# Attention in two layers on one core: the normalisation of x and the addition of expert rows change their place in VectorE's step

## The chip, the cores and the metric

The kernel runs on one core of one Trainium2 chip. The metric is device time in microseconds (us) of one execution. The engines are called PE (TensorE), DVE (VectorE), ACT (ScalarE), POOL (GpSimd) and SP (SyncE, which only issues DMAs here). All five run their own instruction streams; a stream waits for another only at a semaphore.

## The reference, cut to what matters

Two layers act on x, of shape (4, 1024, 256). Each adds a gated cross-attention to 77 context tokens with 16 heads, and then a gated feed-forward part:

```python
for layer in (0, 1):
    xn = layernorm(x)                      # layer 1 also multiplies by ln_gamma and adds ln_beta
    s = q(xn) @ k(context).T * scale       # 16 heads, 77 keys each
    x = x + tanh(g_xattn[layer]) * (softmax(s) @ v(context) @ W_o + b_o)
    x = x + tanh(g_ffn[layer]) * ffn[layer](layernorm(x))
# ffn[0]: 8 experts, the top 2 of each token, weighted; ffn[1]: low rank, 256-64-1024-64-256
```

The weight matrices around the scores and the values are folded per batch before each attention, so that a tile of 128 tokens needs one product for its scores (128 x 1232) and one for its values (1232 x 256). The result of the experts of layer 0 lies in device memory, one row per token and chosen expert (`ys`), and is added to x only while the attention of layer 1 runs: x += weight0 * row0 + weight1 * row1.

## The kernel before, in words

The program is a row of blocks: setup and folding, attention of layer 0, gating, experts, folding of layer 1, attention of layer 1, the low-rank feed-forward part. In the profiled execution the attention of layer 0 lies between about 50 and 305 us, the experts between 420 and 850, the attention of layer 1 between about 900 and 1235.

`attention(...)` is written once and used for both layers. x has 32 tiles of 128 tokens. The work is a software pipeline over steps s: each engine has a function `step(s, par, pair)` in which it does a different stage of several tiles, always in the same written order; the order of the instructions on an engine is that written order, and the semaphores tie the engines together. `drive` unrolls the first and last steps and runs the rest in a loop of four steps. In one step the engines do:

- DVE, in this order: the two additions of expert rows to tile s+4 with `xn` of tile s+3 between them (`add_expert`, L482; `xn`, L494, a tensor_scalar that subtracts the mean and multiplies by the reciprocal root; the additions in layer 1 alone), the low half of the probabilities of tile s-2 (`plo`, L502), the residual of tile s-3 (L512), the statistics of tile s+4 (L515, L523), the row maxima of tile s+1 (L468) and their scaling (`nmax`, L475), the sum of the exponentials of tile s (L529), the third maximum, the reciprocal of that sum (L536), the third scaling (L475, 128x4) and the low half of the transposed x of tile s+2 (L542).
- ACT: 16 exponentials of tile s (L563), in layer 0 the splitting of a piece of expert weights (L835, L836), the high half of the probabilities (L571) and of the transposed x (L577).
- PE: the scores of tile s+1 in three parts (L643), the transposes of the probabilities of tile s-1 (L660) between the second and the third, the transposes of x of tile s+2 (L669), 30 products with the values of tile s-2 (L678).
- POOL: in layer 1 the index of tile s+5 (L588); the bias added to tile s+3 (L605), in layer 1 with gamma before it (L604) and beta at the end (L610); in layer 1 two gathers of the expert rows of tile s+5 (L592, indirect DMAs whose descriptors POOL makes); eps and power for the reciprocal root of tile s+4 (L615, L617); in layer 0 the low half of the expert weights (`w1_lo`, L841); the normalisation of the probabilities of tile s by the reciprocal (L623, 128x1232).

There is one buffer for the gathered rows, so the index of a tile waits (`comb_done`) until both rows of the tile before it have been added.

Of the kernel before, what the change touches and what calls it, by code (L numbers as in the profile page):

```python
# [12 lines left out]
P = 128  # L13
# [9 lines left out]
def flamingo_kernel(nc, a, out):  # L23
# [36 lines left out]
    with ctx:  # L60
        def sb(name, shape, dt=F32):
            return ctx.enter_context(nc.sbuf_tensor(name, shape, dt))

        def sem(name):
            return ctx.enter_context(nc.semaphore(name))

# [39 lines left out]
        topw = sb("topw", [P, 2, T])  # L106
        idx_now = sb("idx_now", [P, 2], I32)
        idx_ring = sb("idx_ring", [P, 2, 2], I32)
# [268 lines left out]
        def attention(name, before, pieces, Gof, layer, softmax_scale, ln_eps, affine, combine,  # L377
# [30 lines left out]
            if combine:  # L408
                idx_done = sem(name + "_idx")
                got = [sem(name + "_rows_0"), sem(name + "_rows_1")]  # L410
                comb_a = sem(name + "_first_expert_added")
                comb_done = sem(name + "_experts_added")
# [39 lines left out]
            with nc.Block() as block:  # L452
# [10 lines left out]
                def _(dve):  # L463
# [13 lines left out]

                    def add_expert(t, k):
                        dve.wait_ge(got[k], 16 * (t + 1))
                        if k:  # L480
                            dve.wait_ge(comb_a, t + 1)
                        nc.vector.scalar_tensor_tensor(  # L482
                            out=tile(t), in0=yrows[:, k, :], scalar=topw[:, k, bass.ds(t, 1)],
                            in1=tile(t), op0=ALU.mult, op1=ALU.add).then_inc(comb_done if k else comb_a, 1)

                    def step(s, par, pair):
                        odd = 1 - par
                        if combine and ok(s + 4):
                            add_expert(s + 4, 0)
                        if ok(s + 3):  # L490
                            t = s + 3
                            dve.wait_ge(rstd_done, t + 1)
                            wait(dve, tx_done, t - 1)
                            nc.vector.tensor_scalar(xnb[:, odd, :], tile(t), mv[:, odd, 0:1], rstd[:, odd, 0:1],  # L494
                                                    ALU.subtract, ALU.mult).then_inc(xn_done, 1)
                        if combine and ok(s + 4):
                            add_expert(s + 4, 1)
                            dve.wait_ge(comb_done, s + 5)
                        if ok(s - 2):
# [43 lines left out]
                    def early(k):  # L543
                        if layer == 0 and k == 0:
                            dve.wait_ge(s_x, 16 * B)
                        step(FIRST + k, (FIRST + k) % 2, 0)
                    vector_before(dve, early)
# [36 lines left out]
                def _(pool):  # L584
                    def index(t):

                        wait(pool, comb_done, t)
                        nc.gpsimd.tensor_copy(idx_now[:], pos[:, :, bass.ds(t, 1)].rearrange("p a b -> p (a b)")).then_inc(idx_done, 1)  # L588

                    def gather(t):  # L590
                        for k in range(2):
                            nc.gpsimd.indirect_dma_start(yrows[:, k, :], None, ys, bass.IndirectOffsetOnAxis(  # L592
                                ap=idx_now[:, k:k + 1], axis=0)).then_inc(got[k], 16)

                    def step(s, par, pair):
                        odd = 1 - par
                        if combine and ok(s + 5):
                            index(s + 5)
                            pool.wait_ge(idx_done, s + 6)
                        if ok(s + 3):  # L600
                            t = s + 3
                            pool.wait_ge(xn_done, t + 1)
                            if affine:
                                nc.gpsimd.tensor_tensor(xnb[:, odd, :], xnb[:, odd, :], ln_gamma, ALU.mult).then_inc(xin_done, 1)  # L604
                            nc.gpsimd.tensor_tensor(tile(t), tile(t), b_row[:], ALU.add).then_inc(bias_done, 1)  # L605
                        if combine and ok(s + 5):
                            gather(s + 5)
                        if affine and ok(s + 3):
                            pool.wait_ge(xin_done, 2 * (s + 3) + 1)
                            nc.gpsimd.tensor_tensor(xnb[:, odd, :], xnb[:, odd, :], ln_beta, ALU.add).then_inc(xin_done, 1)  # L610
                        if ok(s + 4):
                            t = s + 4
                            pool.wait_ge(stats_done, t + 1)
                            wait(pool, xn_done, t - 1)
                            nc.gpsimd.tensor_tensor(rstd[:, par, 1:2], mv[:, par, 1:2], ln_eps, ALU.add).then_inc(eps_done, 1)  # L615
                            pool.wait_ge(eps_done, t + 1)
                            nc.gpsimd.tensor_tensor(rstd[:, par, 0:1], rstd[:, par, 1:2], minus_half, ALU.pow).then_inc(rstd_done, 1)  # L617
                        if layer == 0 and ok(s):
                            w1_lo(pool, s)
                        if ok(s):  # L620
                            pool.wait_ge(rec_done, s + 1)
                            z = S[:, par, 0:HK].rearrange("p (h k) -> p h k", k=SK)
                            nc.gpsimd.tensor_tensor(z, z, srec[:, par, :].unsqueeze(2).to_broadcast([P, H, SK]),  # L623
                                                    ALU.mult).then_inc(nrm_done, 1)
                    def early(k):
                        step(FIRST + k, (FIRST + k) % 2, 0)
                    done = gpsimd_before(pool, early)
                    tail, rest = gpsimd_after(pool)
                    drive(pool, step, FIRST + done, tail)
                    rest()  # L630

# [539 lines left out]
        def experts():  # L1171
            with nc.Block() as block:
# [15 lines left out]
                def _(pool):  # L1188
# [437 lines left out]
        def low_rank_ffn():  # L1626
# [183 lines left out]
            def tensor(pe):  # L1810
# [77 lines left out]
                def rest():  # L1888
# [18 lines left out]
        attention("xattn1", fold_layer1(), pieces1, lambda part, b, c: G1[:, part, b, c, :], 2,  # L1907
                  1.0 / (HD1 ** 0.5 * AS), eps2, True, True, low_rank_ffn())


# [22 lines left out]
```

## Time and profile before

| | |
|---|---|
| time of 3 runs, us | 1362.62, 1364.75 (median), 1366.09 |
| span of the profiled execution, us | 1361.1 |
| own time of the profiled execution | not recorded; the median run lies 3.65 us above that span |
| PE busy | 1137.2 us, 84% |
| DVE busy | 1025.4 us, 75% |
| ACT busy | 666.2 us, 49% |
| POOL busy | 634.2 us, 47% |

The span runs from the first to the last instruction. The busy shares are means over stages that differ: in the experts PE is busy nearly throughout, in the two attentions DVE is. So the profile is read here stage by stage, and within an attention step by step: the distance between two instructions of one line, a fixed number of steps apart, is the length of a step.

In the timeline view a row gives the start, the duration, the engine, the line, the operation and the operands, and in square brackets the time for which the engine stood idle before it with what ended that idle time. A duration runs from the issue to the end, so an instruction that is held up while it runs shows as a long one and not as idle time.

### The profile page before, as it was taken

What the parts mean: (1) busy time and instruction counts of PE and PEld (TensorE: products, weight loads), DVE (VectorE), ACT (ScalarE), POOL (GpSimd) and SP (SyncE); (2) the same over time, 40 slices, a digit from 0 to 9 for tenths busy, and PEclk for the clock granted to TensorE, in tenths of its full rate; (3) what the DMA queues carried; (4) which work ended last, traced back from release to release, by engine and by line L of the source; (5) the groups of instructions that cost most, each with busy time, mean ns of one, the idle gap of its engine ahead of it and who ended that gap; (6) DMA issues with size and microseconds to landing.
All of it is one profiled execution on the core that took longest, in us unless ns stands there. A gap on an engine that the chain in (4) does not pass through costs nothing. (4 is left out here: it accounts for less than half of the span.)

```text
span 1361.1 us, 29482 instructions
## 1 busy us (share of the span) xinstructions
PE 1137.2 (84%) x8900; PEld 903.5 (66%) x8901; DVE 1025.4 (75%) x1803; ACT 666.2 (49%) x1798; POOL 634.2 (47%) x688
## 2 busy tenths in 40 slices
PE   6688878887217999999999999995888898977777
PEld 4466666674116988888988888792666666654333
DVE  4899999979794555555555555367999999977997
ACT  2587777765722232332322332344555555545665
POOL 4666656647732111111122111137888888754540
PEclk9799999997657999999999999998999999988999
DMA  4240000007302211111111121221110111000001
GB/s 160 97 152 1 0 1 0 1 1 249 123 0 81 81 49 46 46 53 48 46 46 50 48 48 47 89 59 31 33 32 24 31 32 32 16 1 1 32 31 62
DMA packets 51179, 67.34 MB, mean 49 GB/s; under 512 B 6708, under 2 KB 41648, under 8 KB 50993
## 3 DMA queue, kind: packets, MB, share of 16 engines
q1 hardware_dynamic: 44209, 47.69, 10.8%
q0 software_dynamic: 6912, 18.88, 5.1%
q8 instruction: 35, 0.57, 0.2%
q14 instruction: 23, 0.19, 0.0%
HBM read 47.95 MB, written 18.61 MB: 49 GB/s over the span
## 5 line engine op out<-in xcount | busy, mean ns | idle before, releaser
L1285 ACT ACTIVATE work<-banks,b_cols 128x256 f32<-128x256 f32 x312 | 131.0, 471 | 299.7 <-PE banks L1223 299.7
L563 ACT ACTIVATE work<-banks,nmax 128x77 f32<-128x77 f32 x1024 | 229.0, 391 | 2.3 <-DVE nmax L475 2.2
L1223 PE MATMUL banks<-work,region_a 128*128 128x256 f16 x1872 | 225.6, 274 | 0.9 <-DVE work L1296 0.9
L1238 PE MATMUL banks<-region_b,work 128*128 x1872 | 223.3, 273 | 0.0
L678 PE MATMUL banks<-region_b,work 128*128 128x256 f16 x1920 | 221.2, 273 | 1.9 <-DVE x_res L512 1.9
L678 PEld LDWEIGHTS banks<-region_b,work 128*128 128x128 f16 x1920 | 188.4, 98 | 24.3 <-DVE work L502 1.5
L1223 PEld LDWEIGHTS banks<-work,region_a 128*128 x1872 | 183.9, 98 | 23.8 <-issue 1.2
L1238 PEld LDWEIGHTS banks<-region_b,work 128*128 128x128 f16 x1872 | 181.5, 98 | 20.3
L1303 DVE CAST work<-work 128x512 f16<-128x512 f32 x156 | 66.3, 425 | 151.4 <-ACT work L1285 151.4
L571 ACT ACTIVATE work<-banks 128x1280 f16<-128x1280 f32 x64 | 79.3, 1239 | 179.2 <-PE banks L660 178.9
L1190 POOL COPY idx_ring<-slot_token 128x2 int32 (+1 forms) x41 | 7.5, 184 | 333.6 <-PE banks L1212 307.0
L623 POOL TENSOR_TENSOR work<-work,srec 128x1232 f32<-128x1232 f32 x64 | 146.4, 2288 | 26.6 <-DVE srec L536 24.3
L660 PE MATMUL banks<-ident,work 128*128 128x128 f32 x640 | 86.0, 283 | 70.9 <-DVE work L502 69.9
L660 PEld LDWEIGHTS banks<-ident,work 128*128 128x128 f32 x640 | 72.4, 145 | 93.0 <-issue 72.4
L643 PE MATMUL banks<-region_a,work 128*128 128x462 f16 (+1 forms) x576 | 117.1, 351 | 14.2 <-DVE work L542 9.2
L1305 DVE TENSOR_TENSOR work<-work 128x512 f16<-128x512 f32 x156 | 108.0, 693 | 5.4
L468 DVE TENSOR_REDUCE smax<-banks 128x6 f32<-128x462 f32 (+1 forms) x192 | 105.0, 572 | 3.2 <-PE banks L643 2.9
L494 DVE TENSOR_SCALAR work<-x_res,mv,rstd 128x256 f32 (+1 forms) x64 | 103.1, 1611 | 4.6 <-POOL rstd L617 3.4
L502 DVE SCALAR_TENSOR_TENSOR work<-banks,work 128x1280 f16<-128x1280 f32 x64 | 95.0, 1484 | 5.8 <-ACT work L571 3.9
L643 PEld LDWEIGHTS banks<-region_a,work 128*128 128x128 f16 x576 | 57.5, 101 | 56.9 <-DVE work L542 14.4
L529 DVE TENSOR_REDUCE ssum<-work 128x16 f32<-128x1232 f32 x64 | 91.7, 1433 | 1.6 <-ACT work L563 1.6
L1197 POOL DMA_INDIRECT work<-xs,idx_ring x80 | 78.2, 978 | 30.7 <-issue 30.7
(219 smaller groups left out, 1811.7 us busy)
## 6 DMA issues: line engine op xcount, KB each, us to landing
ys<-work SPq DMA_DIRECT2D x39, 256.0 KB, 2.1
region_a<-in_L_ffn_W SPq DMA_DIRECT2D x31, 256.0 KB, 2.9
region_b<-in_L_ffn_W SPq DMA_DIRECT2D x7, 1024.0 KB, 8.3
x_res<-in_x SPq DMA_DIRECT2D x4, 1024.0 KB, 11.2
xs<-region_b SPq DMA_DIRECT2D x8, 512.0 KB, 3.7
out<-x_res SPq DMA_DIRECT2D x8, 512.0 KB, 2.9
wkv_early<-in_L_xattn_w_kv SPq DMA_DIRECT2D x6, 256.0 KB, 3.4
work<-xs,idx_ring POOLq DMA_INDIRECT x80, 2.8
```

The costliest lines, as they stand in the source:

```text
L468: nc.vector.tensor_reduce(smax[:, par, h0:h0 + n], pS[:, b, 0:n * SK].rearrange("p (h k) -> p h k", h=n), AX, ALU.max).then_inc(max_done, 1)
L494: nc.vector.tensor_scalar(xnb[:, odd, :], tile(t), mv[:, odd, 0:1], rstd[:, odd, 0:1], ALU.subtract, ALU.mult).then_inc(xn_done, 1)
L502: nc.vector.scalar_tensor_tensor(out=PT[:, par, 1].rearrange("p j n -> p (j n)"), in0=pT, scalar=PS, in1=PT[:, par, 0].rearrange("p j n -> ...
L563: nc.scalar.activation(S[:, par, h * SK:(h + 1) * SK], pS[:, b, at:at + SK], ACT.Exp, bias=nmax[:, par, h:h + 1], scale=softmax_scale).the ...
L623: nc.gpsimd.tensor_tensor(z, z, srec[:, par, :].unsqueeze(2).to_broadcast([P, H, SK]), ALU.mult).then_inc(nrm_done, 1)
L643: last = nc.tensor.matmul(banks[:, 1 + bank, o0:o1], xT[:, par, px, cc, :], Gof(pg, batch, cc)[:, g0:g0 + o1 - o0], start=(n == 0), stop=( ...
L660: last = nc.tensor.transpose(pT[:, j * P:(j + 1) * P], S[:, odd, j * P:(j + 1) * P], ident[:])
L678: last = nc.tensor.matmul(pO, PT[:, par, pp, j, :], VW[:, pv, b2, j, :], start=(n == 0), stop=(n == 3 * J - 1))
L1223: last = nc.tensor.matmul(banks[:, b, (f % 2) * TT:(f % 2) * TT + TT], wA[:, bass.ds(e, 1), o:o + P].rearrange("p a m -> p (a m)"), xgT[:, ...
L1238: last = nc.tensor.matmul(pY[:, s, :], hh[:, b, ph, k, s * P:(s + 1) * P], wB[:, bass.ds(e, 1), o:o + D].rearrange("p a m -> p (a m)"), st ...
L1285: nc.scalar.activation(hf[:, b % 2, k * TT:(k + 1) * TT], banks[:, b, k * TT:(k + 1) * TT], ACT.Gelu, bias=b1f[:, bass.ds(e * FC + (2 * b ...
L1305: nc.vector.tensor_tensor(h_lo, hf[:, b % 2, :], h_hi, ALU.subtract).then_inc(s_lo, 1)
```

## The change

In both attentions DVE's `xn` of tile s+3, and in layer 1 the two additions, leave the start of a step and come behind the third maximum, ahead of the reciprocal. The additions are now for tile s+5 and not s+4. On POOL the bias (with gamma and beta) goes from the start of a step to its end, behind the normalisation; the gathers are for tile s+6 and stand between the eps and the power of the reciprocal root; POOL starts one step earlier in layer 1. The gathered rows have two buffers, the second in a part of the key and value weights that is no longer needed by then, and the index has two as well; the index of tile t now waits for the sums of tile t-2 and no longer of tile t-1. There are two semaphores more, and those of layer 0's attention are cleared on POOL at the end of the experts, to be used again.

```diff
-                got = [sem(name + "_rows_0"), sem(name + "_rows_1")]
+                got = [[sem(name + f"_rows_{q}_{k}") for k in range(2)] for q in range(2)]
...
                     def step(s, par, pair):            # DVE
                         odd = 1 - par
-                        if combine and ok(s + 4):
-                            add_expert(s + 4, 0)
-                        if ok(s + 3):
-                            t = s + 3
-                            dve.wait_ge(rstd_done, t + 1)
-                            wait(dve, tx_done, t - 1)
-                            nc.vector.tensor_scalar(xnb[:, odd, :], tile(t), mv[:, odd, 0:1], rstd[:, odd, 0:1],
-                                                    ALU.subtract, ALU.mult).then_inc(xn_done, 1)
-                        if combine and ok(s + 4):
-                            add_expert(s + 4, 1)
-                            dve.wait_ge(comb_done, s + 5)
...
                         if ok(s + 4):
                             wait(dve, stats_done, s + 3)
+                            if combine:
+                                dve.wait_ge(comb_done, s + 5)
...
                         if ok(s + 1):
                             maximum(s + 1, odd, 2)
+                        if combine and ok(s + 5):
+                            add_expert(s + 5, odd, pair + 2 + par, 0)
+                        if ok(s + 3):
+                            t = s + 3
+                            dve.wait_ge(rstd_done, t + 1)
+                            wait(dve, tx_done, t - 1)
+                            nc.vector.tensor_scalar(xnb[:, odd, :], tile(t), mv[:, odd, 0:1], rstd[:, odd, 0:1],
+                                                    ALU.subtract, ALU.mult).then_inc(xn_done, 1)
+                        if combine and ok(s + 5):
+                            add_expert(s + 5, odd, pair + 2 + par, 1)
                         if ok(s):
                             dve.wait_ge(sum_done, s + 1)
                             wait(dve, nrm_done, s - 1)
                             nc.vector.reciprocal(srec[:, par, :], ssum[:, par, :]).then_inc(rec_done, 1)
...
-                        wait(pool, comb_done, t)
+                        wait(pool, comb_done, t - 1)
...
                     def step(s, par, pair):            # POOL
                         odd = 1 - par
-                        if combine and ok(s + 5):
-                            index(s + 5)
-                            pool.wait_ge(idx_done, s + 6)
-                        if ok(s + 3):
-                            t = s + 3
-                            pool.wait_ge(xn_done, t + 1)
...
-                        if combine and ok(s + 5):
-                            gather(s + 5)
+                        if combine and ok(s + 6):
+                            index(s + 6, par)
+                            pool.wait_ge(idx_done, s + 7)
                         if ok(s + 4):
...
                             nc.gpsimd.tensor_tensor(rstd[:, par, 1:2], mv[:, par, 1:2], ln_eps, ALU.add).then_inc(eps_done, 1)
+                        if combine and ok(s + 6):
+                            gather(s + 6, par)
+                        if ok(s + 4):
+                            t = s + 4
                             pool.wait_ge(eps_done, t + 1)
                             nc.gpsimd.tensor_tensor(rstd[:, par, 0:1], rstd[:, par, 1:2], minus_half, ALU.pow).then_inc(rstd_done, 1)
...
                             nc.gpsimd.tensor_tensor(z, z, srec[:, par, :].unsqueeze(2).to_broadcast([P, H, SK]),
                                                     ALU.mult).then_inc(nrm_done, 1)
+                        if ok(s + 3):
+                            t = s + 3
+                            pool.wait_ge(xn_done, t + 1)
+                            if affine:
+                                nc.gpsimd.tensor_tensor(xnb[:, odd, :], xnb[:, odd, :], ln_gamma, ALU.mult).then_inc(xin_done, 1)
+                            nc.gpsimd.tensor_tensor(tile(t), tile(t), b_row[:], ALU.add).then_inc(bias_done, 1)
+                            if affine:
+                                pool.wait_ge(xin_done, 2 * t + 1)
+                                nc.gpsimd.tensor_tensor(xnb[:, odd, :], xnb[:, odd, :], ln_beta, ALU.add).then_inc(xin_done, 1)
+                    begin = FIRST - 1 if combine else FIRST
...
+                    clear_of("xattn0_")
...
-        yrows = view(work, 4 * HKP + 2 * D + 4 * C * P // 2, [2, D])
+        yrows = [view(work, 4 * HKP + 2 * D + 4 * C * P // 2, [2, D]), wkv1_early[:, 0, 0]]
```

The next two pieces are DVE's instructions in the loop of layer 1's attention, from the sum of the exponentials of one step to the start of the next; the line numbers are those of each kernel (rows called ISA and REGISTER_ALU set up addresses and waits). Before:

```order
L529 TENSOR_REDUCE ssum<-work 128x16
L467 REGISTER_ALU
L468 TENSOR_REDUCE smax<-banks 128x4
L536 RECIPROCAL srec<-ssum 128x16
L475 TENSOR_SCALAR nmax<-smax 128x4
L542 TENSOR_TENSOR work<-banks,work 128x256
L479 ISA
L482 ISA
L482 SCALAR_TENSOR_TENSOR x_res<-work,topw,x_res 128x256
L494 TENSOR_SCALAR work<-x_res,mv,rstd 128x256
L482 ISA
L482 SCALAR_TENSOR_TENSOR x_res<-work,topw,x_res 128x256
```

DVE in the same place of the changed kernel:

```order
L528 TENSOR_REDUCE ssum<-work 128x16
L475 REGISTER_ALU
L476 TENSOR_REDUCE smax<-banks 128x4
L490 ISA
L490 SCALAR_TENSOR_TENSOR x_res<-wkv_early,topw,x_res 128x256
L538 TENSOR_SCALAR work<-x_res,mv,rstd 128x256
L489 REGISTER_ALU
L490 ISA
L490 SCALAR_TENSOR_TENSOR x_res<-wkv_early,topw,x_res 128x256
L545 RECIPROCAL srec<-ssum 128x16
L483 TENSOR_SCALAR nmax<-smax 128x4
L551 TENSOR_TENSOR work<-banks,work 128x256
```

The two additions and `xn` stood behind the reciprocal and stand ahead of it now; nothing is added or dropped on DVE.

POOL in the same loop, one step, from the index to the normalisation of the probabilities, before:

```order
L588 COPY idx_now<-pos 128x2
L599 REGISTER_ALU
L604 TENSOR_TENSOR work<-work,region_b 128x256
L605 ISA
L605 TENSOR_TENSOR x_res<-x_res,b_row 128x256
L592 DMA work<-ys,idx_now 128x256 x2
L609 ISA
L610 TENSOR_TENSOR work<-work,region_b 128x256
L615 TENSOR_TENSOR rstd<-mv,small 128x1
L617 TENSOR_TENSOR rstd<-rstd,small 128x1
L621 REGISTER_ALU
L623 TENSOR_TENSOR work<-work,srec 128x1232
```

POOL in the changed kernel, one step:

```order
L597 COPY idx_now<-pos 128x2
L608 REGISTER_ALU
L613 TENSOR_TENSOR rstd<-mv,small 128x1
L601 DMA wkv_early<-ys,idx_now 128x256 x2
L619 TENSOR_TENSOR rstd<-rstd,small 128x1
L623 REGISTER_ALU
L625 TENSOR_TENSOR work<-work,srec 128x1232
L631 TENSOR_TENSOR work<-work,region_b 128x256
L632 ISA
L632 TENSOR_TENSOR x_res<-x_res,b_row 128x256
L634 ISA
L635 TENSOR_TENSOR work<-work,region_b 128x256
```

Gamma, bias and beta went from ahead of the normalisation to behind it, and the gathers stand between eps and power; POOL has the same instructions per step.

## Rows read from the trace of the kernel before

**Rows 1.** Stretches of both attentions: busy us (instructions) per engine, PE clock, DMA share, GB/s.

```profile
85.00:268.00 183.00, 148.64 (x1265) 123.93 (x1266) 181.86 (x331) 139.81 (x464) 112.33 (x118) 1.00 0.04 14
960.00:1175.00 215.00, 189.54 (x1440) 143.16 (x1439) 212.50 (x384) 119.31 (x433) 176.99 (x217) 1.00 0.11 30
```

**Rows 2.** Timeline of DVE, layer 0: start, us, engine, line, operation, operands.

```profile
81.73 0.24 DVE L536 RECIPROCAL srec<-ssum 128x16 f32<-128x16 f32 x1
...
269.02 0.24 DVE L536 RECIPROCAL srec<-ssum 128x16 f32<-128x16 f32 x1
...
269.55 2.19 DVE L494 TENSOR_SCALAR work<-x_res,mv,rstd 128x256 f32<-128x256 f32 x1
271.66 1.48 DVE L502 SCALAR_TENSOR_TENSOR work<-banks,work 128x1280 f16<-128x1280 f32 x1
...
276.47 0.24 DVE L536 RECIPROCAL srec<-ssum 128x16 f32<-128x16 f32 x1
...
277.00 1.48 DVE L502 SCALAR_TENSOR_TENSOR work<-banks,work 128x1280 f16<-128x1280 f32 x1
```

**Rows 3.** Timeline of POOL, layer 0, beside the L494 of rows 2.

```profile
268.10 1.16 POOL L841 TENSOR_TENSOR region_a<-region_a  x1
269.34 2.25 POOL L623 TENSOR_TENSOR work<-work,srec 128x1232 f32<-128x1232 f32 x1
```

**Rows 4.** Timeline of DVE, an early L494 of layer 0.

```profile
50.56 0.41 DVE L494 TENSOR_SCALAR work<-x_res,mv,rstd 128x256 f32<-128x256 f32 x1 [0.75 <-POOL rstd L617]
```

**Rows 5.** Timeline of PE, layer 0, the transposes of the probabilities.

```profile
273.20 1.31 PE L660 MATMUL banks<-ident,work 128*128 128x128 f32 x10 [1.37 <-DVE work L502]
...
279.41 1.25 PE L660 MATMUL banks<-ident,work 128*128 128x128 f32 x10
```

**Rows 6.** Timeline of DVE, layer 1.

```profile
975.42 0.24 DVE L536 RECIPROCAL srec<-ssum 128x16 f32<-128x16 f32 x1
...
1101.95 0.47 DVE L482 SCALAR_TENSOR_TENSOR x_res<-work,topw,x_res 128x256 f32 x1
1102.34 2.33 DVE L494 TENSOR_SCALAR work<-x_res,mv,rstd 128x256 f32 x1
...
1105.11 1.49 DVE L502 SCALAR_TENSOR_TENSOR work<-banks,work 128x1280 f16<-128x1280 f32 x1
...
1173.12 0.24 DVE L536 RECIPROCAL srec<-ssum 128x16 f32<-128x16 f32 x1
```

**Rows 7.** Timeline of POOL, layer 1, one step.

```profile
1102.05 2.48 POOL L623 TENSOR_TENSOR work<-work,srec 128x1232 f32<-128x1232 f32 x1
1105.23 0.18 POOL L588 COPY idx_now<-pos 128x2 int32 x1 [0.70 <-DVE x_res L482]
...
1108.43 0.95 POOL L592 DMA_INDIRECT work<-ys,idx_now  x1 [0.30 <-issue]
...
1110.92 2.24 POOL L623 TENSOR_TENSOR work<-work,srec 128x1232 f32<-128x1232 f32 x1
```

**Rows 8.** Timeline of PE, end of layer 1, the transposes of the probabilities.

```profile
1178.59 1.28 PE L660 MATMUL banks<-ident,work 128*128 128x128 f32 x10 [1.15 <-DVE work L502]
...
1186.34 1.26 PE L660 MATMUL banks<-ident,work 128*128 128x128 f32 x10
```

**Rows 9.** Timeline of POOL and DVE: a small tensor_scalar issued during a gather.

```profile
938.36 0.95 POOL L592 DMA_INDIRECT work<-ys,idx_now  x1 [0.31 <-issue]
...
938.74 0.73 DVE L475 TENSOR_SCALAR nmax<-smax 128x4 f32<-128x4 f32 x1
```

**Rows 10.** Timeline of POOL and DVE, experts: two inputs from SBUF during a gather.

```profile
604.34 1.00 POOL L1197 DMA_INDIRECT work<-xs,idx_ring  x1 [0.47 <-issue]
...
604.53 0.69 DVE L1305 TENSOR_TENSOR work<-work 128x512 f16<-128x512 f32 x1
```

**Rows 11.** Line L482: DVE's idle time before it, by what ended it (us, times).

```profile
  DMA work<-ys,idx_now: 6.0, 2
```

**Rows 12.** Groups by line and shape, 85 to 268 us: busy us, mean ns, idle.

```profile
L475 DVE TENSOR_SCALAR nmax<-smax 128x4 f32<-128x4 f32 x23 | 2.9, 128 | 0.0
```

More of the change, by code:

```diff
@@ L62, in sb, with clear_of @@
             return ctx.enter_context(nc.sbuf_tensor(name, shape, dt))
+        held = {}
         def sem(name):
-            return ctx.enter_context(nc.semaphore(name))
+            held[name] = nc.alloc_semaphore(name=name)
+            return held[name]
+        def clear_of(prefix):
+            names = [name for name in held if name.startswith(prefix)]
+            nc.clear_and_free_semaphores([held.pop(name) for name in names])
         def view(arena, word, shape, dt=F32):
@@ L106, in flamingo_kernel @@
         topw = sb("topw", [P, 2, T])
-        idx_now = sb("idx_now", [P, 2], I32)
+        idx_now = sb("idx_now", [P, 2, 2], I32)
         idx_ring = sb("idx_ring", [P, 2, 2], I32)
@@ L476, in scaled_maximum, with add_expert @@
                                                 ALU.mult).then_inc(nmax_done, 1)
-                    def add_expert(t, k):
-                        dve.wait_ge(got[k], 16 * (t + 1))
+                    def add_expert(t, q, of_parity, k):
+                        dve.wait_ge(got[q][k], 16 * of_parity + 16)
                         if k:
@@ L482, in add_expert @@
                         nc.vector.scalar_tensor_tensor(
-                            out=tile(t), in0=yrows[:, k, :], scalar=topw[:, k, bass.ds(t, 1)],
+                            out=tile(t), in0=yrows[q][:, k, :], scalar=topw[:, k, bass.ds(t, 1)],
                             in1=tile(t), op0=ALU.mult, op1=ALU.add).then_inc(comb_done if k else comb_a, 1)
@@ L545, in early @@
                             dve.wait_ge(s_x, 16 * B)
-                        step(FIRST + k, (FIRST + k) % 2, 0)
+                        step(FIRST + k, (FIRST + k) % 2, (FIRST + k) // 2)
                     vector_before(dve, early)
@@ L584, in _, with index, gather @@
                 def _(pool):
-                    def index(t):
-                        wait(pool, comb_done, t)
-                        nc.gpsimd.tensor_copy(idx_now[:], pos[:, :, bass.ds(t, 1)].rearrange("p a b -> p (a b)")).then_inc(idx_done, 1)
-                    def gather(t):
+                    def index(t, q):
+                        wait(pool, comb_done, t - 1)
+                        nc.gpsimd.tensor_copy(idx_now[:, q, :], pos[:, :, bass.ds(t, 1)].rearrange("p a b -> p (a b)")).then_inc(idx_done, 1)
+                    def gather(t, q):
                         for k in range(2):
-                            nc.gpsimd.indirect_dma_start(yrows[:, k, :], None, ys, bass.IndirectOffsetOnAxis(
-                                ap=idx_now[:, k:k + 1], axis=0)).then_inc(got[k], 16)
+                            nc.gpsimd.indirect_dma_start(yrows[q][:, k, :], None, ys, bass.IndirectOffsetOnAxis(
+                                ap=idx_now[:, q, k:k + 1], axis=0)).then_inc(got[q][k], 16)
                     def step(s, par, pair):
                         odd = 1 - par
-                        if combine and ok(s + 5):
-                            index(s + 5)
-                            pool.wait_ge(idx_done, s + 6)
-                        if ok(s + 3):
-                            t = s + 3
-                            pool.wait_ge(xn_done, t + 1)
-                            if affine:
-                                nc.gpsimd.tensor_tensor(xnb[:, odd, :], xnb[:, odd, :], ln_gamma, ALU.mult).then_inc(xin_done, 1)
-                            nc.gpsimd.tensor_tensor(tile(t), tile(t), b_row[:], ALU.add).then_inc(bias_done, 1)
-                        if combine and ok(s + 5):
-                            gather(s + 5)
-                        if affine and ok(s + 3):
-                            pool.wait_ge(xin_done, 2 * (s + 3) + 1)
-                            nc.gpsimd.tensor_tensor(xnb[:, odd, :], xnb[:, odd, :], ln_beta, ALU.add).then_inc(xin_done, 1)
+                        if combine and ok(s + 6):
+                            index(s + 6, par)
+                            pool.wait_ge(idx_done, s + 7)
                         if ok(s + 4):
@@ L624, in step @@
                                                     ALU.mult).then_inc(nrm_done, 1)
+                        if ok(s + 3):
[8 more added lines that the diff above has]
+                    begin = FIRST - 1 if combine else FIRST
                     def early(k):
-                        step(FIRST + k, (FIRST + k) % 2, 0)
+                        step(begin + k, (begin + k) % 2, (begin + k) // 2)
                     done = gpsimd_before(pool, early)
                     tail, rest = gpsimd_after(pool)
-                    drive(pool, step, FIRST + done, tail)
+                    drive(pool, step, begin + done, tail)
                     rest()
@@ L1908, in flamingo_kernel @@
                   1.0 / (HD1 ** 0.5 * AS), eps2, True, True, low_rank_ffn())
+        for handle in held.values():
+            nc.release_semaphore(handle)
 _NAMES = ["x", "ctx_1024", "g_xattn", "g_ffn", "L0_xattn_W_kv", "L0_xattn_b_kv", "L0_xattn_W_o", "L0_xattn_b_o",
```

## The prediction

> **What bounds the kernel now.** I read the page's busy shares first, and since they are means over unlike stages, then the table by stretches. In both attentions the reader sees the same: DVE is busy for 181.86 of 183 us in layer 0 and for 212.50 of 215 us in layer 1, while PE, at full clock, has room (148.64 and 189.54) and POOL as well (112.33 and 176.99) [rows 1]. The change touches these two stages alone. So the next view is the timeline of DVE, to find how long a step is and what fills it.
>
> A step of layer 0 takes (269.02 - 81.73) / 24 = 7.80 us, measured from reciprocal to reciprocal over 24 steps [rows 2]. A step of layer 1 takes (1173.12 - 975.42) / 22 = 8.99 us [rows 6]. DVE is full in them, but not all of that is work: `xn` (L494) takes 2.19 us in a step of layer 0 [rows 2], and 0.41 us where POOL is idle [rows 4]. The timeline of POOL says why. The reciprocal at 269.02 releases POOL's normalisation of the probabilities, which runs from 269.34 to 271.59 [rows 3]; `xn` is issued into it at 269.55 and ends at 271.74. It waits, inside its own duration, until POOL has finished. The same stands in layer 1: `xn` at 1102.34 takes 2.33 us beside a normalisation of 2.48 us that ends at 1104.53 [rows 6, 7]. One step on, layer 0 has no `xn` left to do, and there DVE goes from the reciprocal to `plo` in 277.00 - 276.47 = 0.53 us, against 271.66 - 269.02 = 2.64 us with it [rows 2]. So `xn` costs a step of layer 0 2.11 us. And `plo` comes later by as much, for which PE's transposes wait: 1.37 us before those at 273.20 [rows 5].
>
> **The change, layer 0.** `xn` now stands ahead of the reciprocal, so the normalisation that the reciprocal releases cannot be running yet. What may run on POOL there is `w1_lo` (L841): it goes from 268.10 to 269.26, and the new `xn` would be issued where the reciprocal now is, at 269.02 [rows 2, 3]. It waits 0.24 us and runs 0.41 us. The new step of DVE is 7.80 - 2.11 + 0.24 + 0.41 = 6.34 us; without that wait it is 6.10, and with a wait for the whole of `w1_lo` 7.26. PE's step is the next bound: between 273.20 and 279.41, where no `xn` delays it and it does not wait, it takes 6.21 us [rows 5]. The reciprocal comes later in DVE's step by what `xn` takes, and POOL's normalisation with it; this has cover, because PE's transposes now wait until `plo`, and that came 2.64 + 1.48 us after the reciprocal, whereas reciprocal to end of normalisation is 269.34 + 2.25 - 269.02 = 2.57 us. The wait of PE therefore ends with the normalisation next, and not in a longer step. I take 6.30 us, near the sum that includes the wait. POOL's bias, moved behind the normalisation, is needed by DVE's residual six steps later; it hides. Steps that can gain are those from the third tile to the last with an `xn`, 26. Gain: 26 x (7.80 - 6.30) = 39 us; by the bounds 6.21 and 7.26 it is 41 and 14.
>
> **The change, layer 1.** DVE loses the stretch from the first addition to `plo`, 1105.11 - 1101.95 = 3.16 us [rows 6], and gets two additions (0.47 us) and an `xn` (0.41 us) back: 8.99 - 3.16 + 1.35 = 7.18 us. PE's own step, without a wait, is 1186.34 - 1178.59 = 7.75 us [rows 8]. But POOL is worse off than both. From one normalisation to the next it takes 1110.92 - 1102.05 = 8.87 us, of which it waits 0.70 us for the second addition (the single row buffer) and loses 0.24 us of a normalisation that the first addition held up (2.48 against 2.24) [rows 7]. The second buffer takes away the wait. What is left, 8.87 - 0.70 - 0.24 = 7.93 us, is work, and POOL becomes the bound of layer 1.
>
> On top of that comes what POOL and DVE now do to each other. The three moved instructions no longer meet the normalisation; they meet the gathers, which stand between eps and power. The trace has a case on each side. A small tensor_scalar issued 0.38 us into a gather took 0.73 us and ended with the gather, where its mean elsewhere is 0.128 us [rows 9, 12]. A DVE operation with two inputs from SBUF, issued 0.19 us into a gather, took 0.69 us, its usual time [rows 10]. `xn` is of the first kind, the additions are of the second. If nothing is held up, the step is 7.93; if all 1.35 us of the three come into POOL's or DVE's way, it is 9.28. I count the additions as free by their nearest row, and of `xn`'s 0.41 us a part, since POOL leaves 0.30 us open between two gathers [rows 7]: 8.10 us. Gain: 27 x (8.99 - 8.10) = 24 us; by the bounds 29 and -8.
>
> The Trainium skill ("SBUF — State Buffer", section "Who interferes with whom") has a rule for it: DVE and GpSimd share one pair of ports as an exclusive lock, a DVE operation with two SBUF inputs contends only with a GpSimd operation that reads SBUF, one in a two-port mode (tensor_scalar can be) with any, and the whole instruction blocks. The rows above agree with it for both kinds. By the rule the additions would pass beside the gathers and `xn` would not: an estimate of 7.93 + 0.41 = 8.34 us at most, a gain of 18 us in place of 24.
>
> **The rest.** While the pipeline of layer 1 fills, DVE waited 6.0 us in two places for gathered rows [rows 11]; the gathers are issued a step earlier, but scores and exponentials of the first tiles are late next, so I count half, 3 us (0 to 6). Clearing the semaphores is one instruction of POOL behind its last gather of the experts, where PE and DVE still have products of the last tile to finish; nothing, and uncovered about what POOL's small ones take, 0.18 us [rows 7]. Sum: 39 + 24 + 3 = 66 us off a span of 1361.1, 1295.1 us. The own time of that execution is not recorded; the median of the runs shown is 3.65 us above its span, and carrying these over gives 1299 us.
>
> **Rivals.** (1) The gathers take the place of the normalisation: DVE and POOL hold each other up by the full 1.35 us, and layer 1 stays between 8.60 and 9.28. For it speaks that POOL is nearly full, so that DVE will nearly always meet something; against it the operation with two inputs that passed. With layer 0 and the fill as above: 1364.75 - 39 - 3 - 27 x (8.99 - 8.60) = 1312, and at 9.28 1331. (2) `xn` is moved but not freed: in layer 0 it meets the whole of `w1_lo` (7.26, gain 14), in layer 1 it is as in rival 1 at 8.60 (gain 11): 1340. Against it, `w1_lo` starts well ahead of the place where `xn` now comes. (3) Slower: the third scaling (L475, 128x4), a tensor_scalar too, follows the reciprocal on DVE, and the normalisation now comes at once on POOL. If POOL gets in first, the scaling waits for 2.25 us and everything behind it. Layer 0 would be at 6.30 + 2.25 = 8.55, worse by 26 x 0.75 = 20 us; DVE in layer 1 at 7.18 + 2.25 = 9.43, worse by 27 x 0.44 = 12 us: 1364.75 + 32 - 3 = 1394. It decides from a wait of 1.5 us on, where layer 0's gain is gone. Against it: the two stand next to each other today too, and the scaling takes 0.128 us on average over 23 steps [rows 12].
>
> **How the numbers follow.** My forecast, with its own range of 1284 to 1308, has a chance of 0.66; its lower end is PE as the bound in both layers: 41 + 27 x (8.99 - 7.75) + 6 = 80 us off. Rival 1 has 0.22, rival 2 0.06, rival 3 0.04, and 0.02 are left for losses and gains that cancel. The range for 8 in 10 reaches from 1284 to 1322 and takes in most of rival 1. What the measurement can tell from no change is about 0.3%, 4 us. Faster by more than that are the forecast and the first two rivals: 0.94; within it 0.02; slower 0.04.
>
> **What would show it.** In layer 0: `xn` at 0.4 to 0.7 us, reciprocals 6.2 to 6.4 us apart, PE without the 1.37 us before its transposes, or waiting for POOL's normalisation by less. In layer 1: reciprocals 8.0 to 8.2 us apart, POOL busy throughout, without a wait before the index; the additions at 0.47 us beside gathers. The forecast fails if the gathers or the `xn` in layer 1 are long, if the scaling of 128x4 lengthens, or if `xn` in layer 0 takes a microsecond or more.

## The result and the profile after

| | before | after |
|---|---|---|
| median, us (lowest to highest, 4 runs each) | 1363.68 (1360.78 to 1366.09) | 1296.84 (1294.08 to 1301.62) |
| ratio of after to before, 95% interval | | 0.952 (0.950 to 0.954) |
| span of the profiled execution, us | 1361.1 | 1295.6 (own time 1297.37) |

The changed kernel is faster by 66.8 us. The spans differ by 65.5 us. Cut at the first and last reciprocal of each attention (DVE L536, now L545), they differ as follows:

| stretch | before, us | after, us | difference | predicted |
|---|---|---|---|---|
| start to first reciprocal of layer 0 | 60.56 | 60.37 | -0.2 | 0 |
| layer 0, first to last reciprocal | 232.50 | 190.82 | -41.7 | -39 |
| last of layer 0 to first of layer 1: gating, experts, folding, filling | 645.52 | 650.61 | **+5.1** | **-3** |
| layer 1, first to last reciprocal | 282.40 | 254.09 | -28.3 | -24 |
| last reciprocal to end | 140.12 | 139.71 | -0.4 | 0 |

The sum was met because two gains came out larger, by 7.0 us together, and one term had the wrong sign, by 8.1 us. That these misses cancel is luck.

The table by stretches of the kernel after (columns as in [rows 1], stretches of its own):

```profile
85.00:228.00 143.00, 143.00 (x1257) 124.43 (x1255) 141.67 (x324) 139.59 (x463) 111.78 (x118) 1.00 0.05 16
920.00:1110.00 190.00, 189.34 (x1430) 140.11 (x1428) 188.36 (x380) 120.05 (x428) 173.18 (x213) 1.00 0.12 33
```

Where [rows 1] left PE a fifth of layer 0, it is now busy throughout it, and nearly so in layer 1. Layer 0 after, timeline of DVE, then POOL, then PE; these answer [rows 2, 3 and 5]:

```profile
185.06 0.46 DVE L538 TENSOR_SCALAR work<-x_res,mv,rstd 128x256 f32 x1
185.45 0.24 DVE L545 RECIPROCAL srec<-ssum 128x16 f32<-128x16 f32 x1
...
185.96 1.48 DVE L499 SCALAR_TENSOR_TENSOR work<-banks,work 128x1280 f16<-128x1280 f32 x1
187.48 0.48 DVE L511 SCALAR_TENSOR_TENSOR x_res<-banks,gscale,x_res 128x256 f32 x1
...
191.26 0.40 DVE L538 TENSOR_SCALAR work<-x_res,mv,rstd 128x256 f32 x1
191.58 0.25 DVE L545 RECIPROCAL srec<-ssum 128x16 f32<-128x16 f32 x1
191.74 0.10 DVE L483 TENSOR_SCALAR nmax<-smax 128x4 f32<-128x4 f32 x1
```

```profile
184.22 1.16 POOL L854 TENSOR_TENSOR region_a<-region_a  x1
...
190.33 1.16 POOL L854 TENSOR_TENSOR region_a<-region_a  x1
191.90 2.25 POOL L625 TENSOR_TENSOR work<-work,srec 128x1232 f32<-128x1232 f32 x1 [0.41 <-DVE srec L545]
```

```profile
182.14 1.25 PE L673 MATMUL banks<-ident,work 128*128 128x128 f32 x10
...
188.30 1.25 PE L673 MATMUL banks<-ident,work 128*128 128x128 f32 x10
```

`xn` takes 0.40 us and is over before the normalisation starts. It is still issued while `w1_lo` runs, with 0.23 us of it left (191.26 against 191.49), and is none the longer for it; where 0.32 us are left, it takes 0.46 us and ends 0.14 us behind `w1_lo` (185.52 against 185.38). The held `xn` of [rows 2 and 3] ended 0.15 us behind the normalisation as well.

The normalisation waits 0.41 us for the reciprocal, PE's transposes wait for nothing, and they come 6.16 us apart. DVE is nearly as full as PE, with 141.67 of 143 us, so the busy shares alone do not say which of the two is the bound. The rows of DVE do: the residual (L511), which needs PE's products with the values, starts 0.04 us after the instruction before it has ended, where DVE's other instructions start about 0.08 us before that. At this place, and at no other in its step, DVE waits for PE: PE is the bound of layer 0, by little.

Layer 1 after, timeline of DVE, then of POOL; these answer [rows 6 and 7]:

```profile
1042.92 1.15 DVE L483 TENSOR_SCALAR nmax<-smax 128x6 f32<-128x6 f32 x2
...
1045.72 0.47 DVE L490 SCALAR_TENSOR_TENSOR x_res<-wkv_early,topw,x_res 128x256 f32 x1
1046.11 0.40 DVE L538 TENSOR_SCALAR work<-x_res,mv,rstd 128x256 f32 x1
1046.44 0.47 DVE L490 SCALAR_TENSOR_TENSOR x_res<-wkv_early,topw,x_res 128x256 f32 x1
```

```profile
1039.68 2.24 POOL L625 TENSOR_TENSOR work<-work,srec 128x1232 f32<-128x1232 f32 x1
...
1042.57 0.72 POOL L632 TENSOR_TENSOR x_res<-x_res,b_row 128x256 f32 x1
1043.26 0.72 POOL L635 TENSOR_TENSOR work<-work,region_b 128x256 f32<-128x256 f32 x1
...
1045.90 1.11 POOL L601 DMA_INDIRECT work<-ys,idx_now  x1 [0.30 <-issue]
1047.04 0.59 POOL L619 TENSOR_TENSOR rstd<-rstd,small 128x1 f32<-128x1 f32 x1
1047.60 2.24 POOL L625 TENSOR_TENSOR work<-work,srec 128x1232 f32<-128x1232 f32 x1
```

POOL waits for no other engine and takes 7.92 us from one of these normalisations to the next. From reciprocal to reciprocal every fourth step takes about 8.17 us, and the mean is 7.97. The additions and `xn` take their shortest times beside a gather. It is the scaling of 128x6 that is held now: two take 1.15 us, beside bias and beta. Each of 48 takes 671 ns on average, against 152 before. It costs nothing that the rows show, since POOL, the bound, waits for nothing that DVE does.

The folding after, where the new loss is; timeline of POOL, DVE and PE:

```profile
865.39 0.70 POOL L1424 COPY work<-region_a 64x616 f32<-64x616 f32 x1 [5.61 <-PE banks L201]
...
866.63 1.00 POOL L601 DMA_INDIRECT work<-ys,idx_now  x1
```

```profile
870.32 0.48 DVE L490 SCALAR_TENSOR_TENSOR x_res<-work,topw,x_res 128x256 f32<-128x256 f32 x1 [2.83 <-DMA work<-ys,idx_now]
...
872.91 1.04 DVE L490 SCALAR_TENSOR_TENSOR x_res<-work,topw,x_res 128x256 f32<-128x256 f32 x1 [1.73 <-DMA work<-ys,idx_now]
...
874.91 0.46 DVE L1468 SCALAR_TENSOR_TENSOR region_a<-banks,region_a 128x308 f16<-128x308 f32 x1
```

```profile
865.15 2.26 PE L1519 MATMUL banks<-work,region_b 128*128 128x154 f32 x16
...
875.42 4.47 PE L1519 MATMUL banks<-work,region_b 128*128 128x154 f32 x16 [4.98 <-DVE region_a L1468]
```

In the folding DVE does three steps of layer 1 ahead. Its additions are now for tile s+5, so the third of these steps wants tile 2. POOL does two steps there and gathers tile 2 only behind its last copy (L1424). DVE stands 2.83 and 1.73 us for the rows, the fold behind it (L1468) is late, and PE stands 4.98 us. From 873 to 886 us PE's granted clock is then 0.74 on average, between its levels of 1.2 and 2.4 GHz, and the same 16 products take 4.47 us in place of 2.26.

### The profile page after: what moved, and what is told of

Same layout as the page of the kernel before. It is cut to its first block and busy times, and to the rows that moved or that the text cites. A ratio compares the mean times of both kernels' runs of the same rounds, so it can differ in the third digit from the quotient of the medians.

```text
span 1295.6 us, 29480 instructions
## 1 busy us (share of the span) xinstructions
PE 1131.1 (87%) x8900; PEld 904.9 (70%) x8901; DVE 947.4 (73%) x1803; ACT 667.7 (52%) x1798; POOL 630.1 (49%) x688
## 5 line engine op out<-in xcount | busy, mean ns | idle before, releaser
L625 POOL TENSOR_TENSOR work<-work,srec 128x1232 f32<-128x1232 f32 x64 | 143.8, 2246 | 35.4 <-DVE srec L545 35.4
L476 DVE TENSOR_REDUCE smax<-banks 128x6 f32<-128x462 f32 (+1 forms) x192 | 107.9, 574 | 20.3 <-PE banks L656 18.2
L656 PEld LDWEIGHTS banks<-region_a,work 128*128 128x128 f16 x576 | 56.1, 99 | 52.9 <-DVE work L551 11.3
L673 PEld LDWEIGHTS banks<-ident,work 128*128 128x128 f32 x640 | 75.3, 146 | 18.3 <-POOL work L625 8.9
L656 PE MATMUL banks<-region_b,work 128*128 128x308 f16 (+2 forms) x384 | 65.1, 309 | 9.2 <-DVE work L551 4.8
```

The lines of the kernel that those rows point to most:

```text
L476: nc.vector.tensor_reduce(smax[:, par, h0:h0 + n], pS[:, b, 0:n * SK].rearrange("p (h k) -> p h k", h=n), AX, ALU.max).then_inc(max_done, 1)
L656: last = nc.tensor.matmul(banks[:, 1 + bank, o0:o1], xT[:, par, px, cc, :], Gof(pg, batch, cc)[:, g0:g0 + o1 - o0], start=(n == 0), stop=( ...
L673: last = nc.tensor.transpose(pT[:, j * P:(j + 1) * P], S[:, odd, j * P:(j + 1) * P], ident[:])
```

## The experiments

Each diff is against the kernel after, unless it says otherwise. Runs named with one time are single executions; the kernel before took 1362.40 us beside the first four and 1363.17 (median of 7) beside the others.

**Does `xn` lose its time to the normalisation?** The order of before, with the normalisation over 4 of 16 heads:

```diff
-                            z = S[:, par, 0:HK].rearrange("p (h k) -> p h k", k=SK)
+                            z = S[:, par, 0:HK // 4].rearrange("p (h k) -> p h k", k=SK)
```

> The kernel before, with POOL's normalisation of the probabilities over 4 of 16 heads (the other 12 stay unnormalised). Order and waits are those of before. Theory (xn is long because it cannot run beside POOL's normalisation): the normalisation falls from 2.25 to about 0.65 us, and xn of layer 0 with it, from 2.19 to 0.4 to 0.6 us; a step of layer 0 goes from 7.80 to PE's 6.2 to 6.3 us, one of layer 1 from 8.99 to about 7.8, and the time to about 1295 us. Rival (the gain of the change comes from the new order alone, plo ahead of xn): the order is the old one, so xn stays near 2.2 us, the steps near 7.8 and 9.0, the time near 1364.

1290.56 us. Timeline of DVE and POOL, layer 0:

```profile
193.77 0.64 DVE L494 TENSOR_SCALAR work<-x_res,mv,rstd 128x256 f32 x1
```

```profile
193.56 0.70 POOL L623 TENSOR_TENSOR work<-work,srec 128x308 f32<-128x308 f32 x1
```

`xn` ends with the normalisation again, but that is short: 0.64 us in place of 2.19 [rows 2], and a step of layer 0 takes 6.25 us where before it took 7.80, with no instruction moved. A step of layer 1 takes 7.8 us on average, as expected. The length of the neighbour on POOL is the cause. This wait is at no semaphore: it lies inside the instruction's duration, so one engine does wait for another here without one. (DVE is the bound of layer 0 in this run: its residual starts about 0.08 us before the end of the instruction ahead of it, and so does not wait for PE.)

**DVE's part undone** (POOL's order and the two buffers stay):

```diff
-  # ahead of the reciprocal: add_expert(s + 5, 0); xn of s + 3; add_expert(s + 5, 1)
+  # the same three at the end of the step, behind xlo
```

> The changed kernel with DVE's three moved instructions put back to the end of the step, behind the low half of the transposed x (so again beside POOL's normalisation); POOL's new order, the earlier gathers and the second buffers stay. Theory (the meeting with the normalisation is what costs): xn of layer 0 is again about 2.2 us and the step 7.8 us; in layer 1 the stretch of the three is again about 3.2 us and the step about 9.0; time about 1365 to 1370 us. Rival (POOL's order and the second buffer carry the gain): steps of 6.2 and 8.0, time near 1297; or half of it, layer 1 alone at 8.0, near 1340.

1414.22 us, slower than before. Layer 0 is back at 7.80 us. Layer 1 takes 9.4 to 12.4 us a step, a short and a long one in turn, far above what was expected. Timeline of DVE and POOL, layer 1:

```profile
1083.02 0.52 DVE L548 TENSOR_SCALAR work<-x_res,mv,rstd 128x256 f32 x1
1083.47 5.09 DVE L490 SCALAR_TENSOR_TENSOR x_res<-work,topw,x_res 128x256 f32 x1
```

```profile
1083.44 0.60 POOL L619 TENSOR_TENSOR rstd<-rstd,small 128x1 f32<-128x1 f32 x1
1083.99 2.25 POOL L625 TENSOR_TENSOR work<-work,srec 128x1232 f32<-128x1232 f32 x1
1086.20 0.72 POOL L631 TENSOR_TENSOR work<-work,region_b 128x256 f32<-128x256 f32 x1
1086.88 0.71 POOL L632 TENSOR_TENSOR x_res<-x_res,b_row 128x256 f32 x1
1087.56 0.71 POOL L635 TENSOR_TENSOR work<-work,region_b 128x256 f32<-128x256 f32 x1
```

The second addition is issued 0.03 us behind the power and ends only 0.29 us after beta, five instructions of POOL later. So it goes in every other step; in the steps between, `xn` is the one held, for about 3 us. POOL's new order without DVE's is worse than neither, because it puts three more instructions directly behind the normalisation, and DVE does not get in between.

**Is it enough that `xn` is issued ahead of the normalisation?** In layer 0 it stands behind the reciprocal:

```diff
-  xn; reciprocal; third scaling (nmax, 128x4)
+  reciprocal; xn; third scaling (nmax, 128x4)
```

> The changed kernel, in layer 0 alone xn directly behind the reciprocal and not ahead of it; layer 1 as in the changed kernel. Theory (whichever of the two is issued first goes first, the other waits): xn is issued about 0.16 us behind the start of the reciprocal, the normalisation about 0.32 us behind it, so xn stays at 0.40 us, the normalisation is held up by 0.2 to 0.3 us (2.25 to about 2.5), and the step stays with PE at 6.16 us; time near 1297. Rival (xn must stand ahead of the reciprocal): xn at 2.0 to 2.3 us, the step near 7.8 us, time near 1339.

1349.86 us; a step of layer 0 takes 8.02 us. Timeline of DVE, POOL and PE:

```profile
182.08 0.24 DVE L545 RECIPROCAL srec<-ssum 128x16 f32<-128x16 f32 x1
182.24 0.32 DVE L550 TENSOR_SCALAR work<-x_res,mv,rstd 128x256 f32 x1
182.48 2.21 DVE L483 TENSOR_SCALAR nmax<-smax 128x4 f32<-128x4 f32 x1
184.61 0.41 DVE L557 TENSOR_TENSOR work<-banks,work 128x256 f16<-128x256 f32 x1
```

```profile
182.41 2.26 POOL L631 TENSOR_TENSOR work<-work,srec 128x1232 f32<-128x1232 f32 x1
```

```profile
185.08 1.35 PE L662 MATMUL banks<-region_b,work 128*128 128x462 f16 x9 [1.36 <-DVE work L557]
```

`xn` does get in first, as expected. But the place between the reciprocal and the normalisation that it releases is 0.33 us wide and holds one instruction. The scaling comes second, 0.07 us behind the normalisation, and pays 2.21 us. My expectation stopped at `xn` and did not ask what is issued next.

**DVE alone.** The kernel before, with `xn` of layer 0 ahead of the reciprocal and POOL's order as it was:

```diff
-  xn at the start of the step
+  if not combine: xn ahead of the reciprocal        # POOL: bias still ahead of eps, power, normalisation
```

> The kernel before, in layer 0 alone xn moved on DVE ahead of the reciprocal; POOL keeps its old order, with the bias (which waits for xn) at the start of its step; layer 1 as before. Theory (POOL's new order is needed as well): the reciprocal root, the split of the weights and the normalisation now queue behind a bias that waits for xn, so the loop is xn, bias 0.73, roots 0.8, weights 1.16, normalisation 2.25, transposes 1.2, scores 0.5, maximum 0.47, xn 0.4: about 7.5 us a step, PE waiting for the normalisation; time near 1356. Rival (DVE's move is all of it): 6.2 to 6.3 us a step, time near 1322.

1362.44 us, against 1362.40 for the kernel before; a step of layer 0 takes about 7.64 us. Timeline of POOL and PE:

```profile
185.40 0.72 POOL L611 TENSOR_TENSOR x_res<-x_res,b_row 128x256 f32 x1 [2.81 <-DVE work L537]
...
187.98 2.25 POOL L629 TENSOR_TENSOR work<-work,srec 128x1232 f32<-128x1232 f32 x1
```

```profile
182.65 1.31 PE L666 MATMUL banks<-ident,work 128*128 128x128 f32 x10 [1.24 <-POOL work L629]
```

The bias waits 2.81 us for the later `xn`, with POOL's eps, power and normalisation queued behind it, and PE waits for the normalisation. So bias behind normalisation is no side matter: in layer 0 both halves of the change are needed. In layer 1 DVE's half was not tried alone.

**One row buffer.** The kernel after with a single one:

```diff
-                        wait(pool, comb_done, t - 1)
+                        wait(pool, comb_done, t)
-        yrows = [view(...), wkv1_early[:, 0, 0]]
+        yrows = [view(...)] * 2
```

> The changed kernel with one buffer for the gathered rows again (the index waits for the additions of the tile before). Theory (the second buffer is what lets the gathers stand ahead of the normalisation): the loop of layer 1 becomes second addition, index 0.27, eps 0.27, gathers 2.5, power 0.55, normalisation 2.25, transposes 1.2, scores 0.9, maximum 0.47, the three instructions 1.2: about 9.6 us a step, time 40 to 45 us above the changed kernel, about 1340. Rival (the buffer does little, the wait before the index was 0.70 us): 7.9 to 8.2 us a step, time up to 1304.

1356.93 us, 60 us above the changed kernel where 40 to 45 were expected; most steps of layer 1 take 9.75 to 10.2 us, four of them 11.3 to 11.8. Timeline of POOL and PE:

```profile
1047.81 0.18 POOL L597 COPY idx_now<-pos 128x2 int32 x1 [1.89 <-DVE x_res L490]
```

```profile
1043.92 1.31 PE L673 MATMUL banks<-ident,work 128*128 128x128 f32 x10 [1.92 <-POOL work L625]
```

POOL's index waits 1.89 us for the second addition, and its gathers now stand ahead of the normalisation, for which PE waits. With POOL's new order, layer 1's gain needs the second buffer.

**Is POOL the bound of layer 1?** Without the addition of beta:

```diff
-                                nc.gpsimd.tensor_tensor(xnb[:, odd, :], xnb[:, odd, :], ln_beta, ALU.add)
```

> The changed kernel without the addition of beta on POOL in layer 1 (0.69 us a step; that term is left out). Theory (POOL is the bound of layer 1 at 7.92 us a step): the step falls to the next bound, PE at 7.75 us, and POOL waits 0.5 us a step; time 4 to 5 us less, about 1292. Rival (DVE is the bound, it has no idle time in layer 1 either): the step stays at 7.92, or falls only as far as its waits for POOL become shorter.

1286.29 us (ratio to before 0.943, 0.942 to 0.945). Timeline of POOL, layer 1:

```profile
1030.61 0.18 POOL L597 COPY idx_now<-pos 128x2 int32 x1
1031.11 0.19 POOL L613 TENSOR_TENSOR rstd<-mv,small 128x1 f32<-128x1 f32 x1 [0.32 <-POOL idx_now L597]
```

A step takes 7.71 us in place of 7.92. Beta took 0.72 us, so only 0.21 of it was on the path, and POOL now has idle time; two scalings of 128x6, which are no longer held, take 0.21 us together. POOL was the bound of layer 1, with PE 0.21 us behind it: DVE, which had no idle time, now waits 15.1 us for PE's scores in 920 to 1110 us. The two profiled executions differ by 6.3 us, of which layer 1, first to last reciprocal, accounts for 6.2 (247.9 against 254.1 us). The medians differ by 10.6, where 4 to 5 were expected; what the other 4 are is not shown.

**Is the loss in the folding the late gather?** POOL does a third step ahead:

```diff
                         early(1)
-                return 2
+                        early(2)
+                return 3
```

> The changed kernel with one more of POOL's steps of layer 1 (index, roots and gathers of the third tile) put ahead of POOL's last copy in the folding, where POOL waits 5.6 us. Theory (the changed kernel loses 7.8 us in the folding because DVE's third early step waits 2.83 and 1.73 us for rows whose gathers stand behind that copy; PE then stands idle for 4.98 us and goes on at its lower clock): DVE's two waits go, PE's wait goes, the folding is as long as before the change; time 7 to 8 us below the changed kernel, about 1289. Rival (the filling of the pipeline is paced by POOL anyway, so what is won comes back as a wait later): less than 3 us, about 1295.

1289.67 us (1286.18 to 1293.91), ratio 0.948 (0.946 to 0.949). Timeline of POOL, DVE and PE in the folding, and the stretch that answers 873 to 886 us of the kernel after:

```profile
862.25 0.95 POOL L601 DMA_INDIRECT work<-ys,idx_now  x1 [0.31 <-issue]
...
864.24 0.69 POOL L1424 COPY work<-region_a 64x616 f32<-64x616 f32 x1 [0.43 <-PE banks L201]
```

```profile
866.25 0.45 DVE L490 SCALAR_TENSOR_TENSOR x_res<-work,topw,x_res 128x256 f32<-128x256 f32 x1
```

```profile
869.16 2.37 PE L1520 MATMUL banks<-work,region_b 128*128 128x154 f32 x16
```

```profile
864.00:877.00 13.00, 12.06 (x69) 10.67 (x67) 8.99 (x14) 6.97 (x10) 5.99 (x10) 1.00 0.57 120
```

The gathers of tile 2 stand ahead of the copy, DVE waits for no rows, PE does not stop there, and its clock stays at 1.00 in this stretch. From the last reciprocal of layer 0 to the first of layer 1 it takes 643.53 us, 7.1 less than after and 2.0 less than before. The medians differ by 7.2 us. So the loss was the late gather. This version beats both kernels.

**Gamma and beta on DVE**, in the version just shown, as two three-input operations (POOL keeps the bias):

```diff
-  DVE: xn (subtract mean, multiply rstd)       POOL: * gamma, + beta
+  DVE: (x - mean) * gamma; then * rstd + beta
```

> The kernel of the third early step, and gamma and beta of layer 1 moved from POOL to DVE: xn becomes two operations of three inputs each, (x - mean) * gamma and then * root + beta, 0.47 us each in place of 0.40; POOL loses two of 0.69 us. Theory (POOL is the bound of layer 1, PE next at 7.75, DVE's own work about 7.6): the step goes from 7.92 to 7.75 us, 4 to 5 us below the kernel of the third early step, about 1285. Rival (DVE, which shows no idle time in layer 1, is the bound): the step grows by about 0.5 us, 14 us above it, about 1303.

1290.65 us (1285.23 to 1291.96), ratio 0.948 (0.946 to 0.949): the same as the version above, where less was expected. The steps of layer 1 do take 7.71 us, and its last reciprocal comes 5.5 us earlier in the profile (1139.17 against 1144.70). But from there to the end it takes 144.3 us against 139.7, in a part that the edit does not touch. In the two stretches of 20 us from 1203 the granted clock is 0.84 and 0.91; the same part of the version above has 1.00. The edit is not the cause: the run with `xn` behind the reciprocal, whose edit is in layer 0 alone, shows the same clocks there (0.84 and 0.91, from 1268) and takes 144.1 us from the last reciprocal to the end, where the changed kernel itself has 139.7. Why one execution loses clock there and another does not stays open.

## Why the prediction was right in its sum, and where it was wrong

- **What bounds the kernel before:** held. `xn` was long because of the normalisation beside it; shortening that alone gave 6.25 us a step in layer 0.
- **Layer 0, 6.30 us and 39 us:** moving `xn` away from the normalisation worked as said, and the step came out at 6.16 us, the gain at 41.7. The term of 0.24 us for `w1_lo` failed: `xn` is issued into `w1_lo` as foreseen, with 0.23 us left, and still takes 0.40 us; over 23 steps it takes 420 ns on average, against 0.41 us alone [rows 4]. The prediction added the wait to the whole of `xn`. By the rows a held `xn` ends about 0.15 us behind POOL's instruction, so only what goes beyond 0.41 - 0.15 = 0.26 us of waiting adds to it (an estimate from these rows; no run tested it by itself). So DVE fell to the 6.10 us that the prediction gave without the wait, below PE's step, and PE became the bound, which the prediction had as the next one.
- **Layer 1, 8.10 us and 24 us:** POOL became the bound, as said, and the run without beta shows it. The term of 0.17 us for the gathers was mis-sized: a step takes 7.97 us on average, 0.04 above the 7.93 without any hold-up, and the first 27 steps gave 28.1 us. The part of `xn` that was to wait for a gather [rows 9] did not: it is issued 0.21 us into one and takes 0.40 us, where the scaling of [rows 9] was issued 0.38 us into one. The additions take 0.47 us, as said. The held instruction was another, the scaling of 128x6, and the step does not show it.
- **The rule of the Trainium skill:** the run with DVE's part undone and the one with `xn` behind the reciprocal show DVE standing for POOL, once a two-input operation and once a tensor_scalar. The Trainium skill ("SBUF — State Buffer", section "Who interferes with whom") says that whoever issues first gets the shared ports for its whole instruction and the other blocks. The 0.07 us that cost the scaling 2.21 us agree; the 5.09 us are more than one instruction, as the wait went on over five. The 8.34 us worked out from the rule for `xn` against the gathers did not come.
- **The rest, 3 us of gain (0 to 6): this step failed.** It came out as a loss of 5.1 us. The prediction saw that gathers are issued a step earlier, and missed that DVE's additions move a step earlier too, in the steps done ahead within the folding, where POOL's gather of tile 2 still stood behind a copy that waits for PE. What was late next was not scores and exponentials but the rows: DVE's wait for them went only from 6.0 [rows 11] to 4.6 us, and moved to where PE waits for DVE. The run with POOL's third step ahead took all of it back.
- **Rivals:** the gathers did not take the place of the normalisation (rival 1). Rival 3's mechanism is real: 2.21 us against its 2.25, in the run where `xn` stood between reciprocal and scaling. In the changed kernel the scaling keeps the one place ahead of the normalisation and takes 0.10 us.

## What to carry to other kernels

A DVE duration that is far longer than the instruction takes alone, and ends with a neighbour's instruction on POOL, was a wait here, and what mattered was which instruction is issued directly behind the one that releases POOL: that place took one instruction, and the second paid 2.21 us. When instructions of a pipeline are moved by a step, go through the steps that run ahead of the loop as well: there the producer's order is another, and a wait of 4.6 us on DVE became 5 us on PE, and then a lower clock. Move both sides together: DVE's half alone, tried in layer 0, gave nothing, and POOL's half alone gave nothing in layer 0 and a loss in layer 1.

## What the runs showed of the hardware that was not expected

- DVE's wait for POOL is not limited to one instruction: an addition of 0.47 us took 5.09 us over five instructions of POOL that followed each other without a gap.
- A held `xn` ends about 0.15 us behind the instruction of POOL that holds it, in layer 0 and in layer 1 of the kernel before alike (271.74 against 271.59 in [rows 2 and 3], 1104.67 against 1104.53 in [rows 6 and 7]). What was left of POOL's instruction when `xn` was issued cost nothing up to about 0.25 us: 0.40 us with 0.23 left, 0.46 with 0.32.
- A second gather of a pair, beside DVE's three instructions, takes up to 1.12 us in place of 0.95 and DVE loses nothing. Without the tensor_scalar, with three-input operations only, it took 1.22 us in the run with gamma and beta on DVE, which speaks against `xn` as the cause; which instruction delays it was not settled.
- A stop of PE of 4.98 us was followed by 16 products at about half speed (4.47 us against 2.26).
